# Row scatters in parts of 4, 8 and 4, 71 expert steps with the empty ones between experts, and split first waits in a two-block kernel

### What is the reference?

```python
x = x + attn0(layernorm(x))             # 16 heads of 8, ALiBi, causal
x = x + expert_choice(layernorm(x))     # 8 experts, 256 tokens each
# "mixer": uv = layernorm(x) @ Win + b; silu(v), 3-tap convolution, a scan over the 512 tokens,
# u * silu(scan) @ Wout + b + layernorm(x), then a layer norm with weights; added to x
x = x + mixer(layernorm(x))
# "experts": top 2 of 8 for every token, weights by a softmax over the two
y = rmsnorm(layernorm(x), rms_w)
x = x + layernorm(x) + sum_over_top2(w_e * (silu(y @ W1[e].T) * (y @ W2[e].T)) @ W3[e].T)
```

### What does the change do?

- The 16 scatters of a group: 4 at the end of the routing step itself, 8 in the next step (4 and 4), 4 in the step after, two on each side of the power of a later group's norm.
- `measure` (statistics of a group's norm) moves from the end of VectorE's step to just behind the `bn_stats` that it reads.
- 71 expert steps in place of 72. The left-over steps are counted (71 less the steps needed), and each of the first so many experts gets one behind its own last step. An empty step still waits for the scatter before it; the first step of an expert that follows an empty one does so no more.
- The mixer's start: the small parameters are loaded first, on ScalarE's queue and with a semaphore of their own; GpSimd no longer waits for any weight, ScalarE for the parameters alone, TensorE for the weights only ahead of its first product with them, VectorE only ahead of the bias rows. ScalarE runs a one-column Silu ahead of the work. The block ends without GpSimd's drain.
- Two semaphores of the residual (t1, t2) become one.

```diff
-NPAIR = 72
+NPAIR = 71
...
-        block = ctx.enter_context(nc.Block())
+        block = ctx.enter_context(nc.Block(no_gpsimd_drain=True))
...
-            for dst, src in ((prm_s[:], prm), (win_s[:], win), (wout_s[:], wout)):
+            for dst, src in ((win_s[:], win), (wout_s[:], wout)):
...
-            pool.wait_ge(s_w, 16 * (TT + 3))
...
                     pool.tensor_copy(trow[:, :, C + E].bitcast(I32), ids[:]).then_inc(s_set, 1)
-                for g, lo in ((group(s, 7), 0), (group(s, 8), GT)):
-                    if g is not None:
-                        scatter(g, lo, lo + GT)
+                if (g := group(s, 7)) is not None:
+                    scatter(g, 4, 8)
+                if (g := group(s, 8)) is not None:
+                    scatter(g, 12, 14)
                 if (g := group(s, 4)) is not None:
                     pool.wait_ge(s_var, g + 1)
                     pool.tensor_tensor(rr[:, g], vv[:, g], ghalf[:], ALU.pow).then_inc(s_gp, 1)
+                if (g := group(s, 7)) is not None:
+                    scatter(g, 8, 12)
+                if (g := group(s, 8)) is not None:
+                    scatter(g, 14, 16)
+                if (g := group(s, 6)) is not None:
+                    scatter(g, 0, 4)
             for n in range(FLIGHT):
                 pool.wait_ge(s_tab[n], 16 * 2 * nt // FLIGHT)
         @block.tensor
         def _(pe):
-            pe.wait_ge(s_w, 16 * (TT + 3))
...
                     i.then_inc(s_tr, 1)
+                    if s == 0:
+                        pe.wait_ge(s_w, 16 * (TT + 2))
                     pe.wait_ge(s_xT, s + 1)
...
+            act.dma_start(prm_s[:], prm).then_inc(s_prm, 16)
             for t in range(TT):
                 act.dma_start(rows_s[:, :, t], rows.partition_broadcast(P)).then_inc(s_w, 16)
-            act.wait_ge(s_w, 16 * (TT + 3))
+            act.wait_ge(s_prm, 16)
             act.wait_ge(s_set, 3)
             act.activation(decay[:], col(LA), ACT.Exp, scale=-1.0).then_inc(s_pre, 1)
+            act.activation(th[:, 0:1], mhalf[:, 0:1], ACT.Silu)
...
             dve.wait_ge(s_pre, 5)
+            dve.wait_ge(s_w, 16 * (TT + 2))
...
-                    dve.tensor_tensor(t2[:], x_all[:, TT * r:TT * r + TT, :], rows_s[:, 2], ALU.add).then_inc(s_t2, 1)
+                    dve.tensor_tensor(t2[:], x_all[:, TT * r:TT * r + TT, :], rows_s[:, 2], ALU.add).then_inc(s_t1, 1)
                 tap(0)
                 if live(r, nb):
-                    dve.wait_ge(s_t1, r + 1)
-                    dve.wait_ge(s_t2, r + 1)
+                    dve.wait_ge(s_t1, 2 * r + 2)
...
                         link(i)
+                        measure(r // 2)
                 if (g := group(s, 6)) is not None:
...
-                if (g := group(s, 4)) is not None:
-                    measure(g)
...
+            link(dve.memset(after[:], 0.0))
             link(dve.tensor_scalar(cnt2[:], cnt[:], 1.0 / PAIR, None, ALU.mult))
             link(dve.tensor_tensor(full[:], iota[:, 0:NPAIR].unsqueeze(1).to_broadcast([P, E, NPAIR]),
                                    cnt2[:].unsqueeze(2).to_broadcast([P, E, NPAIR]), ALU.is_lt))
             link(dve.tensor_reduce(tiles[:], full[:], AX, ALU.add))
+            link(dve.tensor_reduce(total[:], tiles[:], AX, ALU.add))
+            link(dve.tensor_tensor(extra[:], iota[:, 0:E], total[:].to_broadcast([P, E]), ALU.add))
+            link(dve.tensor_scalar(extra[:], extra[:], float(NPAIR), None, ALU.is_lt))
+            link(dve.tensor_tensor(tiles[:], tiles[:], extra[:], ALU.add))
             link(dve.tensor_tensor_scan(last[:], onesf[:], tiles[:], 0.0, ALU.mult, ALU.add))
             row = lambda a: a[:].unsqueeze(1).to_broadcast([P, NPAIR, E])
+            link(dve.tensor_tensor(ends[:], last[:], extra[:], ALU.mult))
+            link(dve.tensor_tensor(full2[:], row(ends), iota[:, 1:NPAIR + 1].unsqueeze(2).to_broadcast([P, NPAIR, E]), ALU.is_equal))
+            link(dve.tensor_reduce(after[:, 1:NPAIR + 1], full2[:], AX, ALU.add))
+            dve.tensor_tensor(keep[:], after[:, 0:NPAIR], after[:, 1:NPAIR + 1], ALU.is_le)
...
-            dve.tensor_scalar(empty[:], ef[:], float(E), 32.0, ALU.is_ge, ALU.mult)
             link(dve.tensor_scalar(rowf[:], ef[:], float(CAP), None, ALU.mult))
             link(dve.scalar_tensor_tensor(out=rowf[:], in0=rel[:], scalar=float(PAIR), in1=rowf[:], op0=ALU.mult, op1=ALU.add))
-            link(dve.tensor_scalar(rowf[:], rowf[:], float(E * CAP), None, ALU.min))
-            link(dve.tensor_tensor(firsts[:], firsts[:], empty[:], ALU.max))
+            link(dve.scalar_tensor_tensor(out=rowf[:], in0=after[:, 1:NPAIR + 1], scalar=float(E * CAP), in1=rowf[:], op0=ALU.mult,
+                                          op1=ALU.max))
+            link(dve.tensor_tensor(firsts[:], firsts[:], keep[:], ALU.mult))
+            link(dve.scalar_tensor_tensor(out=firsts[:], in0=after[:, 1:NPAIR + 1], scalar=32.0, in1=firsts[:], op0=ALU.mult, op1=ALU.max))
...
-            lo, hi = unroll, NPAIR - unroll
+            lo, hi = unroll, unroll * (NPAIR // unroll - 1)
...
-                pool.wait_ge(s_sc[n], 32 * NPAIR // 3)
+                pool.wait_ge(s_sc[n], 32 * len(range(n, NPAIR, 3)))
```

More of the change, by code:

```diff
@@ L1382, in mixer @@
         s_w, s_p, s_set, s_xs, s_hs, s_n, s_r, s_xn, s_tr, s_xT, s_uv, s_vs, s_c0, s_c, s_dv, s_yr, s_ys, s_z, s_o, s_open, \
-            s_bias, s_hn, s_t1, s_x3, s_pre, s_v, s_ahead, s_big, s_t2 = (sem(n) for n in (
+            s_bias, s_hn, s_t1, s_x3, s_pre, s_v, s_ahead, s_big, s_prm = (sem(n) for n in (
                 "weights", "powers", "set", "x_stats", "h_stats", "chain", "shift", "xn_ready", "turned", "xT_ready", "uv_ready",
                 "v_ready", "conv0", "conv", "dv_ready", "y_ready", "silu_y", "z_ready", "out_ready", "residual_in_psum", "bias_parts",
-                "hn_ready", "t1_ready", "x3_ready", "prepared", "v_product", "loaded_ahead", "big_loaded", "t2_ready"))
+                "hn_ready", "t1_ready", "x3_ready", "prepared", "v_product", "loaded_ahead", "big_loaded", "columns_loaded"))
         s_ld = [sem(f"loaded{n}") for n in range(2)]
@@ L1412, in mixer @@
         cmp, full2 = gb("cmp", [P, NPAIR, E]), gb("full2", [P, NPAIR, E])
-        ef, rel, e7, firsts, empty, rowf, limf = (gb(n, [P, NPAIR]) for n in ("ef", "rel", "e7", "firsts", "empty", "rowf", "limf"))
+        ef, rel, e7, firsts, keep, rowf, limf = (gb(n, [P, NPAIR]) for n in ("ef", "rel", "e7", "firsts", "keep", "rowf", "limf"))
+        total, extra, ends, after = gb("total", [P, 1]), gb("extra", [P, E]), gb("ends", [P, E]), gb("after", [P, NPAIR + 1])
         psM = ctx.enter_context(nc.psum_tensor("gt_psM", [P, 4, GT, E], F32))
@@ L1658, in step @@
                     if not isinstance(b, int) or b >= 2:
-                        act.wait_ge(s_t1, b - 1)
+                        act.wait_ge(s_t1, 2 * b - 3)
                     for t in range(TT):
```

### What does the profiler show before the change?

How to read it: one execution, slowest core, us unless ns; L and a number is a source line. 1 busy time by engine, 2 the same in 40 slices (tenths; PEclk the granted TensorE clock), 3 DMA queues, 4 the chain that set the end, 5 groups by cost and what they waited for, 6 DMA issues and landing times. The chain is left out here.

```text
span 1571.7 us, 31366 instructions
## 1 busy us (share of the span) xinstructions
PE 1105.9 (70%) x9304; PEld 724.4 (46%) x9305; DVE 977.3 (62%) x2496; ACT 811.0 (52%) x1797; POOL 846.4 (54%) x911
## 2 busy tenths in 40 slices
PE   1788888888768888849413725566542389999996
PEld 0333333334333333348402614444331278888885
DVE  2788887888768887648574338677754033333332
ACT  0477777777657776701120325656644145545552
POOL 1455555565545555334102533377877367777776
PEclk7799999999989999965555958676755699999998
DMA  4533333333333334146102434112112234444443
GB/s 108 164 89 90 96 90 91 89 90 90 91 82 90 90 96 107 49 151 216 67 0 68 99 78 137 32 46 99 61 53 96 57 52 64 66 64 62 67 64 38
DMA packets 101822, 131.37 MB, mean 84 GB/s; under 512 B 23763, under 2 KB 72723, under 8 KB 98499
## 3 DMA queue, kind: packets, MB, share of 16 engines
q0 software_dynamic: 40608, 44.17, 17.4%
q1 hardware_dynamic: 53042, 72.55, 15.0%
q10 hardware_dynamic: 8032, 12.93, 2.3%
HBM read 65.72 MB, written 63.33 MB: 82 GB/s over the span
## 5 line engine op out<-in xcount | busy, mean ns | idle before, releaser
L551 DVE TENSOR_REDUCE mx<-psS 128x2 f32<-128x768 f32 (+3 forms) x384 | 387.5, 1041 | 120.3 <-PE psS L442 118.9
L622 ACT ACTIVATE probs<-psE 128x512 f32<-128x512 f32 (+2 forms) x768 | 351.5, 523 | 129.0 <-PE psE L456 125.8
L344 POOL TENSOR_SCALAR_AFFINE_SELECT probs<-probs 128x512 f32<-128x512 f32 x256 | 161.5, 641 | 250.8 <-ACT probs L622 250.7
L2095 POOL DMA_INDIRECT out<-ex_y,ex_xg x144 | 224.3, 1557 | 110.2 <-DVE ex_y L2077 82.8
L456 PE MATMUL psE<-qop,kop 63*128 63x512 bf16 (+3 forms) x1024 | 186.5, 307 | 53.9 <-ACT probs L622 28.3
L468 PE MATMUL psY<-probs,vaug 128*32 128x512 f32 (+3 forms) x2048 | 168.2, 447 | 10.0 <-POOL probs L344 10.0
L1493 POOL DMA_INDIRECT expert_tab<-gt_table_rows,gt_idx x128 | 132.4, 1034 | 41.8 <-issue 39.4
L442 PE MATMUL psS<-kop,qop 61*128 61x128 bf16 (+3 forms) x1024 | 140.8, 307 | 0.0
L2077 DVE TENSOR_SCALAR ex_y<-ex_psY,ex_wc 128x128 f32<-128x128 f32 x144 | 43.9, 346 | 153.1 <-DMA out<-ex_y,ex_xg 107.8
L437 PE MATMUL psS<-maskq,spread 64*128 64x128 bf16 (+2 forms) x1536 | 115.2, 225 | 15.4 <-DVE mx L551 15.0
L2026 PE MATMUL ex_psY<-ah_w3s,ex_h 128*128 (+1 forms) x864 | 110.7, 278 | 13.3 <-DVE ex_h L2083 13.3
(11 more groups left out here) (317 smaller groups left out, 2260.6 us busy)
## 6 DMA issues: line engine op xcount, KB each, us to landing
y_scr<-ysb SPq DMA_DIRECT2D x64, 256.0 KB, 2.6
qkv_scr<-parts SPq DMA_DIRECT2D x32, 384.0 KB, 2.6
ex_xg<-expert_tab SPq DMA_DIRECT2D x72, 137.0 KB, 2.1
qop<-qkv_scr POOLq DMA_DIRECT2D x30, 192.0 KB, 4.8
kop<-qkv_scr POOLq DMA_DIRECT2D x30, 192.0 KB, 6.5
pj_num<-y_scr SPq DMA_DIRECT2D x16, 256.0 KB
pj_rec<-rec_scr SPq DMA_DIRECT2D x16, 256.0 KB
x_scr<-x_all ACTq DMA_DIRECT2D x16, 256.0 KB, 3.3
```

Of the source, the lines that this page charges most:

```text
L344: pool.affine_select(diag, diag, [[0, HG], [1, P]], ALU.is_ge, 0.0, base=0, channel_multiplier=-1).then_inc(s_msk, 1)
L551: dve.tensor_reduce(out, src, AX, ALU.max).then_inc(s_su, 1)
L622: act.activation(probs[st % 2][j][:, 2 * p + h0:2 * p + h0 + nh, :].rearrange("p h q -> p (h q)"), ring_bank(st, k)[:, 0:nh * W[j]], ACT.E ...
L2095: pool.indirect_dma_start(out, bass.IndirectOffsetOnAxis(ap=at, axis=0), y[m][:, a], None, compute_op=ALU.add)\
```

### How fast was the old version?

| | |
|---|---|
| time, median of 3 | 1573.73 us (1566.52 to 1575.48) |
| the profiled execution's own time | 1573.45 us |
| its span | 1571.7 us |
| TensorE busy with matmuls | 1105.9 us, 70% |
| VectorE busy | 977.3 us, 62% |
| ScalarE busy | 811.0 us, 52% |
| GpSimd busy | 846.4 us, 54% |
| expert scatters (L2095), 144 | 224.3 us busy, 1557 ns each |
| table scatters (L1493), 128 | 132.4 us busy, 1034 ns each |

### What happened to the run time?

Faster: a run takes 0.84% less time than it did.

The change took the median from 1574.61 us to 1563.13 us (8 executions each), 11.5 us or 0.73% less; the measured ratio, which is not formed from the two medians, is 0.9916 (95% interval 0.9894 to 0.9937), 0.84% less. Two later comparisons of the same two kernels gave medians of 1557.1 against 1576.1 us (ratio 0.9870, 0.9833 to 0.9908) and 1559.1 against 1577.7 us (0.9884, 0.9839 to 0.9929): 19.0 and 18.6 us less. The profiled execution took 1553.57 us, with a span of 1551.8 us, 19.9 us less than the profiled one of before.

What follows compares the result with a forecast made beforehand. It took TensorE to pace the experts, GpSimd's scatters their end and the mixer's tail, and weight waits the mixer's start. Savings of 10.1 + 5.0 + 2.5 + 0.5 = 18 us gave 1556 us, range 1547 to 1567 us.

Steps and rivals of the forecast that it cites:

- Expert stage: Expert steps: one step fewer and two empty steps moved from the end to between experts, 10.1 us less.
- The count of 69 working steps: Expert stage: three empty steps read at the end, so 69 of 72 do work.
- Tail of the mixer: From about 1170 us GpSimd scatters back to back, 1.26 us each; four done earlier give 5.0 us less.
- Start of the mixer: GpSimd's powers waited for the last weight, 5.4 us behind the variance; not all comes back, estimated 2.5 us less.
- Drain of GpSimd's queue at the end of the mixer's block: End of the mixer's block: the drain left out may give half a microsecond.
- Steady steps of the mixer between its start and its tail: Mixer's steady steps: nothing saved, as work per pair of steps is the same.
- the prediction's strongest way to a slower kernel: Early scatters delay odd steps' powers in GpSimd's queue; 3 us in each of eight groups costs 24 us, about 1580 us.

Runs made afterwards that it cites:

- the expert part alone: Kernel before with only 71 expert steps, the two empty ones between experts: 1568.35 us against 1576.1 us, ratio 0.9934 (0.9912 to 0.9956).

### Why was the prediction right, and where it was not?

The prediction forecast 1556 us, 18 us less than before, in a range of 1547 to 1567 us; measured were 1563.1 us at first and 1557.1 and 1559.1 us later. The main cause of the measured gain is the expert stage, 11.2 us of the 19.9 us between the profiled executions, and it was named: empty steps at the end cost over 6 us each, as each waits for the scatter before it, while an empty step between two experts takes over a wait that the next expert's first step would have. With 71 steps and the two empty ones between experts the stage took 321.1 to 321.6 us in three traces, and 325.3 us in a fourth, with the old mixer, in which TensorE's lower clock cost one step 1.7 us; in three with the 72 steps of before it took 331.9 to 334.5 us. With the same 71 steps and the two empty ones at the end it took 325.5 us, and those two steps stood 6.1 and 6.3 us behind their predecessors.

Two other terms were off in opposite directions: between the profiled executions the mixer's end without the drain gave 1.2 us more than forecast (1.7 us instead of 0.5 us), and the way from the mixer's begin to its last powers 1.2 us less (1.3 us instead of 2.5 us). That the sum came out close to the later comparisons is in part luck.

- Expert stage, forecast 10.1 us less: 11.2 us between the profiled executions. From the fourth result to the last it lost 10.8 us (281.7 against 292.5 us); the start up to the fourth result took 1.4 us less, and the end behind the last result 1.0 us more. The count of 69 working steps held. One thing in it was not foreseen: the boundary into the last expert took 7.74 us instead of 6.32 us.
- Tail of the mixer, GpSimd's scatters into the experts' table behind the last powers of the layer norms, forecast 5.0 us less by four scatters done earlier: from the last powers to the last scatter it took 60.8 us in the three traces of the change, against 65.8 us. With the scatters split in parts and nothing else changed that stretch was 60.5 us, and the time 5.1 us less (ratio 0.9958, 0.9937 to 0.9980).
- Start of the mixer, forecast 2.5 us from first waits that end earlier: this step failed. With the start's edits alone the third powers came 2.7 us sooner, and the fourth not at all (30.5 us into the mixer in both). The forecast took the second batch's work to be as long as before, only earlier. It was not: TensorE, which now begins sooner and then idles 2.0 us (2.4 us with the start's edits alone) ahead of the second batch, where it had gone from one to the next without a gap, ran that batch's first products at the lower of its two clock levels, 2.07 us instead of 1.12 us for the same pair. All five traces with the start's edits show it (1.97 to 2.08 us), none of the three without (1.12 to 1.13 us).

The rows behind this are those of the stretch's busy times (start:end, length, busy us of PE, PEld, DVE, ACT and POOL with instructions, granted TensorE clock, DMA share, GB/s). After, the stretch of the first batch's end and that of the second batch's products:

```profile
930.76:935.76 5.00, 2.88 (x10) 1.93 (x9) 4.62 (x25) 2.00 (x5) 1.27 (x2) 0.70 0.18 52
935.76:940.76 5.00, 4.18 (x8) 1.59 (x8) 2.71 (x8) 2.66 (x5) 1.99 (x2) 0.66 0.06 7
```

Before, the same two:

```profile
931.47:936.47 5.00, 4.31 (x8) 1.94 (x9) 3.34 (x17) 3.04 (x4) 1.21 (x2) 0.50 0.06 14
936.47:941.47 5.00, 4.31 (x18) 2.60 (x16) 4.45 (x14) 3.64 (x8) 1.96 (x2) 0.87 0.12 42
```

The granted clock in the second stretch is 0.66 against 0.87 of full speed; in the stretch ahead of it TensorE was busy for 2.88 us against 4.31 us. The Trainium skill, "TensorE: Matmul & The Clock Gate", Part 1, section "What's actually happening", says that the share of clock pulses that reaches the array is set "based on how busy the PE has been recently"; these rows agree, with 2.07 and 1.12 us for the same work.

Beside the scatter split the start's edits did better than alone. In the four traces that have both, the fourth powers came 29.1 to 30.2 us into the mixer and the fifth 38.5 to 39.6 us; in the four that lack one or both, 30.0 to 30.5 us and 40.8 to 41.2 us. The last powers of the whole change (249.6 to 250.9 us) stand 0 to 2.1 us earlier than in the two traces that have the old mixer (250.9 and 251.7 us), and some 2 to 3 us earlier than in the one trace of the split alone (252.8 us). So about as much as was forecast was kept, but the split's delay took part of it back. Why the two help each other is not shown.

- Drain of GpSimd's queue at the end of the mixer's block, forecast half a microsecond with no row behind it: under-sized. From the last scatter's start to the first expert load it took 3.5 to 3.6 us in all five traces without the drain and 5.0 to 5.2 us in all three with it, about 1.6 us. No run took out the drain alone, but it is the only edit that stands between the two.
- Steady steps of the mixer between its start and its tail, forecast as costing nothing: nearly. The early scatters do stand ahead of the odd steps' powers, which was the prediction's strongest way to a slower kernel. With the scatter split alone the first of these powers came about 1 us later, and the last 252.8 us into the mixer instead of 250.9 to 251.7 us. The feared 3 us in each of eight groups did not come. In GpSimd's queue the powers of a group's norm (2.94 us) stood right ahead of the odd steps' powers before, and stand earlier now, so the 5 us of early scatters replaced 2.9 us of other work there.

The parts add up: the expert stage's edits (7.8 us), the scatter split (5.1 us) and the start's edits with the drain (4.9 us), measured alone, make 17.8 us by the medians, and the whole was 19.0 us faster in the same comparison, within their intervals.

What stays open is why the first comparison showed 11.5 us. Its eight executions of the change ran from 1553.6 to 1566.6 us; those above 1563 us had a mean granted clock of 0.823 to 0.829, the three below 1560 us one of 0.834 to 0.837. The kernel before shows the same link in the later comparisons: 13 executions at 0.830 or more took 1573.8 us in the mean, 25 below it 1578.1 us; for the change it is 1557.4 us (11 executions) and 1564.4 us (5, all of them from the first comparison). Between executions of like clock the change is thus worth 16.4 and 13.7 us, and the first comparison met the lower clock more often than the later ones. No trace was kept of the change in one of those five. A trace at 0.824, with the expert stage's edits alone, took 3.0 us more than the kernel before (at 0.832) ahead of the mixer and 1.0 us more in it, and lost 1.7 us in one expert step to the lower clock. The eight traces show that the code ahead of the mixer, which is the same in all, takes 910.1 to 921.5 us; in the three traces of the change it varies by 4.7 us, their mixer by 1.3 and their expert stage by 0.5 us. That fits, but it doesn't show where those five executions lost their time, nor what makes the clock differ.

### What carries over to other kernels?

Steps that have nothing to do are best put where a wait stands anyway: moved from the end to a boundary between experts, an empty step cost its 4.15 us of engine time and no wait of its own, against 6.1 us at the end. A queue that is the last to finish costs what it still has to do behind the last thing that others wait for, here 1.26 us per scatter, so start some of its work wherever the engine idles, and look whether that delays what others wait for (here by about 1 us). An earlier start is not a gain until something later has moved: follow it, here to the fourth and the last powers, before counting it.

### What was not expected of the hardware?

- GpSimd's drain at the end of a block costs about 1.6 us, even though the queue had just waited for every one of its scatters: 5.0 to 5.2 us with it, 3.5 to 3.6 us without.
- Where TensorE started earlier and had a gap before its next work, that next work was slower: 1.97 to 2.08 us in five traces, against 1.12 to 1.13 us in three, for two products of 128 x 512.
- The boundary into the last expert took 7.1 to 8.0 us in the three traces of the change and in that of the expert part alone, and 6.2 to 6.3 us in the other four. In the four long ones it is the wait of the 62nd result instead of the 60th, which with 71 steps comes shortly behind the end of the loop of six steps a pass, and the queues that load instructions moved two or three packets within it; in the other four they moved none. Loading the steps that stand written out behind the loop is thus a candidate for the cause, but no run tests it.
- With the expert part alone a later step took 5.84 us instead of 4.15 us: TensorE's clock had fallen to the lower level behind that boundary, and four of its products took 1.91 us instead of 1.03 us. In the first trace of the whole change an idle stretch of 1.89 us at the same place left it at 1.00.
